# Stacks of q and k moved within SBUF, a bank of PSUM for the row maxima, and two pieces of work moved in a masked cross-attention

**Profiler page.** The page is one execution under the profiler, slowest core; times in us unless marked ns, Lnnn a source line. Parts: engine busy times, 40 slices in busy tenths (PEclk is TensorE's granted clock), DMA queues, the critical chain, the costliest instruction groups (busy, mean ns, idle before and its releaser), DMA issues.

```text
span 443.0 us, 5727 instructions
## 1 busy us (share of the span) xinstructions
PE 390.0 (88%) x2018; PEld 217.5 (49%) x2018; DVE 301.8 (68%) x557; ACT 234.9 (53%) x464; POOL 91.8 (21%) x65
## 2 busy tenths in 40 slices
PE   8899999947976796697888999889999999999993
PEld 7686899426854576583312222323245443444341
DVE  4788885699888889545999998781243553644344
ACT  3855445696434567341177888686833434334330
POOL 5028750000006787320450000050000000000000
PEclk9999999985999999999999999999999999999998
DMA  7955000000000500045154000000211111111200
GB/s 234 235 134 191 1 1 1 0 0 2 0 1 26 164 1 3 0 139 142 36 147 112 2 1 3 1 2 1 65 32 24 49 24 49 31 41 25 71 0 24
DMA packets 24449, 22.32 MB, mean 50 GB/s; under 512 B 9519, under 2 KB 18869, under 8 KB 24421
## 3 DMA queue, kind: packets, MB, share of 16 engines
q1 hardware_dynamic: 23592, 21.34, 18.0%
q0 software_dynamic: 160, 0.39, 0.3%
q10 hardware_dynamic: 669, 0.23, 0.2%
HBM read 18.12 MB, written 3.70 MB: 49 GB/s over the span
## 4 chain that ended last, share of the span: by engine, by line
PE 56%; DVE 24%; POOL 8%; ACT 4%; issue 3%; DMA 3%; SPq 1%; POOLq 0%; DVEq 0%; ACTq 0%
PE ps L1238 13%; PE ps L1249 13%; DVE nm L1683 6%; PE ps L1044 5%; PE ps L1142 4%; POOL reg L513 3%; PE ps L997 3%; PE ps L1130 3%; POOL reg L484 3%; PE ps L1031 2%; DVE reg L1436 2%; PE ps L925 2%; PE ps L1119 1%; DMA qk_stacks<-reg 1%; PE ps L1053 1%
## 5 line engine op out<-in xcount | busy, mean ns | idle before, releaser
L1683 DVE TENSOR_REDUCE nm<-ps 128x2 f32<-128x1024 f32 x64 | 75.6, 1219 | 11.9 <-PE ps L1119 11.6
L777 ACT ACTIVATE reg<-ps 128x512 f32<-128x512 f32 x128 | 68.9, 602 | 21.0 <-PE ps L1130 20.2
L1768 DVE TENSOR_TENSOR reg<-reg,ffnT 128x512 f32<-128x512 f32 x64 | 42.9, 691 | 47.7 <-ACT reg L821 35.4
L821 ACT ACTIVATE reg<-ps,cols 128x512 f32<-128x512 f32 x64 | 43.6, 687 | 59.2 <-PE ps L1238 59.2
L1238 PE MATMUL ps<-xT,wreg 128*128 128x512 f32 x128 | 61.9, 609 | 0.0
L1249 PE MATMUL ps<-reg,wreg 128*128 128x512 f32 x128 | 57.8, 594 | 0.0
L1130 PE MATMUL ps<-prep,Kst 50*128 50x512 bf16 x128 | 38.2, 383 | 3.6 <-DMA prep<-mrow 2.7
L484 POOL TENSOR_TENSOR reg<-reg,sr 128x1232 f32<-128x1232 f32 x16 | 35.9, 2249 | 21.7 <-DVE sr L1447 12.9
L1044 PE MATMUL ps<-vreg,reg 128*128 128x128 f32 x320 | 38.3, 275 | 0.0
L1249 PEld LDWEIGHTS ps<-reg,wreg 128*128 128x128 f32 x128 | 23.8, 190 | 29.3 <-issue 27.8
L1044 PEld LDWEIGHTS ps<-vreg,reg 128*128 128x128 f32 x320 | 37.0, 192 | 0.7 <-issue 0.7
(11 more groups left out here) (204 smaller groups left out, 561.4 us busy)
## 6 DMA issues: line engine op xcount, KB each, us to landing
ffnT<-probs_d SPq DMA_DIRECT2D x16, 256.0 KB, 3.2
wreg<-in_L_ffn_w SPq DMA_DIRECT2D x1, 2048.0 KB, 8.8
qk_stacks<-reg SPq DMA_DIRECT2D x8, 192.0 KB, 2.9
prep<-qk_stacks SPq DMA_DIRECT2D x6, 192.0 KB, 3.8
Kst<-qk_stacks SPq DMA_DIRECT2D x6, 192.0 KB, 4.7
wreg<-in_L_xattn_w_q SPq DMA_DIRECT2D x2, 512.0 KB, 6.6
wreg<-in_L_xattn_w_k SPq DMA_DIRECT2D x2, 512.0 KB, 7.7
wreg<-in_L_xattn_w_v SPq DMA_DIRECT2D x2, 512.0 KB, 8.0
```

The source lines that it names most:

```text
L777: act.activation(Eb[:, n % NE, :], ps[:, e_bank("scores", n), :], ACT.Exp, scale=SH ** -0.5)\
L821: act.activation(hT[:, y % 2, c, :], ps[:, 2 + n % 2, :], ACT.Relu, bias=cols[:, y % E * EC + c:y % E * EC + c + 1]).then_inc(m_relu, 1)
L1683: dve.tensor_reduce(nm[:, it % 2, 2 * p:2 * p + 2, t], ps[:, bank:bank + 2, :], AX.X, ALU.max, negate=True).then_inc(a_max, 1)
L1768: dve.tensor_tensor(hT[:, y % 2, c, :], hT[:, y % 2, c, :], pbc[:, y % PB], ALU.mult).then_inc(m_scaled, 1)
```

**Timings so far.**

| what | value |
|---|---|
| median of 3 runs | 448.42 us (444.75 to 450.2) |
| profiled execution | 444.86 us, span 443.0 us, granted clock 0.978 |
| busy share | TensorE 88%, VectorE 68%, ScalarE 53%, GpSimd 21% |
| chain that ended last, share of the span | TensorE 56%, VectorE 24%, GpSimd 8%, ScalarE 4%, issue 3%, DMA 3% |
| masked tile: GpSimd addition, normalization | 2.59 us, 2.25 us |
| masked tile: VectorE mask product, maxima, shift, sums, reciprocal | 1.43, 1.43, 1.04, 1.02, 0.25 us |
| six part stores issued by SyncE from 191.81 us | 3.97 us |
| last output product of the masked stage, from 194.62 us | 2.40 us |
| stack loads, 192 KB each, to landing | 3.8 us (q), 4.7 us (k) |

**Computes.**

```python
x = x + tanh(g_xattn[0]) * L0_xattn(layernorm(x), ctx, ctx)
x = x + tanh(g_ffn[0]) * L0_ffn(layernorm(x))               # quantized gate, up, down
x = x + tanh(g_xattn[1]) * L1_xattn(ctx, layernorm(x), mask)
x = x + tanh(g_ffn[1]) * L1_ffn(layernorm(x))

def L1_xattn(key, query, mask):     # x (2, 512, 128), 16 heads of 64, 77 keys
    score = einsum('bnid,bnkd->bnik', q, k) / sqrt_d
    score = score * m + NEG * (1.0 - m)
    attn = softmax(score, axis=-1)
    out = einsum('bnij,bnjk->bnik', attn, v)
    return einsum('bnlj,njk->blk', out, w_o)

def L1_ffn(x):                      # 16 heads of 8, 512 rows, 8 experts
    x = conv(x); q, k, v = split(x @ wqkv.T + bqkv, 3)
    scores = einsum('bhqd,bhkd->bhqk', q, k) / sqrt(8)
    ...
    return layernorm(x + moe_out, ln2_g, ln2_b)
```

**Change tried.** Each slot of a stack is now written by a move of its own from the parts' tile in SBUF straight into the stack's tile (24 moves of 64 KB for a batch instead of 12 stores and 8 or 12 loads); the moves are issued by SyncE, GpSimd and ScalarE, and the first score of a batch waits for all of them. In the masked stage VectorE copies the 11 maxima of a tile into bank 7 of PSUM and reads them there in the shift; the two waits between the shift and GpSimd's addition and normalization go. The output products of that stage use bank 6 alone, so each waits for the residual of the tile before. The Newton step of the layernorm for the second batch stands ahead of the first mask product, and the remaining weight pieces stand behind tile 3's scores instead of tile 2's.

```diff
-        LOADS = [((0,), (1,), (2, 3)), ((0, 1), (2, 3))]
-        stacked = [{quads[0]: sem(f"stacked{b}{quads[0]}") for quads in LOADS[b]} for b in range(B)]
+        pool_out = [sem(f"pool_out{b}") for b in range(B)]
...
-        LATER = {0: (VO1_JOBS + 1,), 1: (VO1_JOBS + 2,), 2: range(VO1_JOBS + 3, len(JOBS))}
+        LATER = {0: (VO1_JOBS + 1,), 1: (VO1_JOBS + 2,), 3: range(VO1_JOBS + 3, len(JOBS))}
...
+        def out_bank(u):
+            return 6 if u >= T else 6 + u % 2
...
         def part_store(eng, b, q, n, done=None):
...
             for h in range(2):
-                dst = stack_d[b, q, h].rearrange("(s d) (g t) -> (d g) s t", d=SH, g=SG)
-                src = parts[HALF * h:HALF * (h + 1), n, q, :].unsqueeze(1)
-                eng.dma_start(dst[:, slots[0]:slots[-1] + 1:step], src.to_broadcast([HALF, len(slots), S]))\
-                   .then_inc(done or parts_out[b], 16)
-        def stack_load(eng, b, q, quads):
...
+                src = parts[HALF * h:HALF * (h + 1), n, q, :]
+                for slot in slots:
+                    row = HALF * h + SH * slot
+                    eng.dma_start((Qst, Kst)[q][row:row + SH, b].rearrange("d g t -> d (g t)"), src).then_inc(done or parts_out[b], 16)
...
-            for q, n in ((0, 0), (1, 0), (0, 1)):
-                sp.wait_ge(part[q], n + 1)
-                part_store(sp, 0, q, n)
-            sp.wait_ge(parts_out[0], 16 * 8)
-            sp.wait_ge(pool_out, 16 * 4)
-            for quads in LOADS[0]:
-                for q in range(2):
-                    stack_load(sp, 0, q, quads)
+            for q in range(2):
+                sp.wait_ge(part[q], 1)
+                part_store(sp, 0, q, 0)
             max_row(0)
-            for n in range(3):
-                sp.wait_ge(qk_cut, 2 * n + 1)
-                for q in range(2):
-                    part_store(sp, 1, q, n)
+            sp.wait_ge(qk_cut, 1)
+            for q in range(2):
+                part_store(sp, 1, q, 0)
             max_row(1)
...
             for u in range(T, 2 * T + 1):
-                if u < 2 * T:
-                    pool.wait_ge(cx_sub, u + 1)
                 if u > T:
                     norm(u - 1)
                 if u + 2 < 2 * T:
...
+            pool.wait_ge(qk_cut, 5)
+            for n in (1, 2):
+                for q in range(2):
+                    part_store(pool, 1, q, n, pool_out[1])
...
             cross(1)
+            act.wait_ge(part[0], 2)
+            part_store(act, 0, 0, 1)
             act.wait_ge(part[1], 3)
             part_store(act, 0, 1, 2)
...
-                        if j >= 2:
+                        if l and j:
+                            pe.wait_ge(cx_res, u)
+                        elif j >= 2:
                             pe.wait_ge(cx_res, u - 1)
                         for r in range(RT):
-                            last = pe.matmul(ps[:, 6 + u % 2, 0:D], PT[:, u % 2, r * P:(r + 1) * P], VO[:, b, r, :],
+                            last = pe.matmul(ps[:, out_bank(u), 0:D], PT[:, u % 2, r * P:(r + 1) * P], VO[:, b, r, :],
...
-                if quad in stacked[b] and t == 0 and p == 0:
-                    pe.wait_ge(stacked[b][quad], 16 * 4)
+                if it % QUADS == 0 and t == 0 and p == 0:
+                    pe.wait_ge(parts_out[b], 16 * (12 if b else 18))
+                    pe.wait_ge(pool_out[b], 16 * (12 if b else 6))
...
+                banked = ps[:, 7, 0:DVE_HEADS]
...
                     dve.wait_ge(cx_max, u + 1)
-                    dve.wait_ge(cx_add, min(i + 2, T) if i else 1)
-                    dve.tensor_tensor(src[:, 0:DVE_HEADS], src[:, 0:DVE_HEADS], mx[:, u % 2, 0:DVE_HEADS].unsqueeze(2)
+                    dve.tensor_copy(banked, mx[:, u % 2, 0:DVE_HEADS]).then_inc(cx_banked, 1)
+                    dve.wait_ge(cx_banked, i + 1)
+                    dve.tensor_tensor(src[:, 0:DVE_HEADS], src[:, 0:DVE_HEADS], banked.unsqueeze(2)
                                       .to_broadcast([P, DVE_HEADS, KEYS]), ALU.add).then_inc(cx_sub, 1)
...
                 ln_stats(2, 1, x_sb, TB)
+                ln_newton(2, 1)
                 mask_scores(0)
...
                     if k == 0:
-                        ln_apply(2, 1, x_sb, TB)
+                        ln_apply(2, 1, x_sb, TB, newton=False)
```

More of the change, by code:

```diff
@@ L75, in flamingo_gated_two_layers @@
         probs_d = nc.dram_tensor("probs_d", [B, E, S], F32, kind="Internal").ap()
-        stack_d = nc.dram_tensor("qk_stacks", [B, 2, 2, MROW, SG * S], BF16, kind="Internal").ap()
         x_sb = sb("x_sb", [P, T, D])
@@ L221, in flamingo_gated_two_layers @@
         parts_out = [sem(f"parts_out{b}") for b in range(B)]
-        pool_out = sem("pool_out")
-        LOADS = [((0,), (1,), (2, 3)), ((0, 1), (2, 3))]
-        stacked = [{quads[0]: sem(f"stacked{b}{quads[0]}") for quads in LOADS[b]} for b in range(B)]
+        pool_out = [sem(f"pool_out{b}") for b in range(B)]
         a_mrow = [sem(f"a_max_rows{n}") for n in range(2)]
@@ L239, in flamingo_gated_two_layers @@
         last_gate = sem("last_gate")
+        cx_banked = sem("cx_maxima_in_bank")
         x1_pool = sem("x1_pool")
@@ L256, in tr_bank @@
         def tr_bank(n, b):
-            return CBANK[b][0] if n == 3 else {(0, 0): 2, (1, 1): 6, (2, 0): 3}.get((n, b), 7)
+            return CBANK[b][0] if n == 3 else {(0, 0): 2, (1, 1): 6, (2, 0): 3, (2, 1): 6}.get((n, b), 7)
         JOBS = ([("ctx", 0, 0)] + [("Q", 0, i) for i in range(2)] + [("K", 0, i) for i in range(3)]
@@ L531, in _ @@
             pool.wait_ge(part[1], 2)
-            part_store(pool, 0, 1, 1, pool_out)
+            part_store(pool, 0, 1, 1, pool_out[0])
             pool.wait_ge(part[0], 3)
-            part_store(pool, 0, 0, 2, pool_out)
+            part_store(pool, 0, 0, 2, pool_out[0])
             pool.wait_ge(cx_nrm, 2 * T)
             pool.wait_ge(qk_ev, 2)
-            pool.wait_ge(parts_out[0], 16 * 8)
-            pool.wait_ge(pool_out, 16 * 4)
+            pool.wait_ge(parts_out[0], 16 * 18)
+            pool.wait_ge(pool_out[0], 16 * 6)
             pool.wait_ge(a_cut, 2)
@@ L1371, in ln_newton, with ln_apply @@
                 dve.scalar_tensor_tensor(lnt[:, 4], lnt[:, 5], 1.5, lnt[:, 2], ALU.add, ALU.mult).then_inc(ln_nr, 1)
-            def ln_apply(n, b, src, first):
+            def ln_apply(n, b, src, first, newton=True):
                 k = ln_i(n, b)
                 at = b * TB
-                ln_newton(n, b)
+                if newton:
+                    ln_newton(n, b)
                 dve.wait_ge(ln_nr, 3 * k + 3)
@@ L1453, in residual @@
                     dve.wait_ge(cx_o, u + 1)
-                    dve.scalar_tensor_tensor(x_sb[:, i, :], ps[:, 6 + u % 2, 0:D], tg[:, l:l + 1], x_sb[:, i, :],
+                    dve.scalar_tensor_tensor(x_sb[:, i, :], ps[:, out_bank(u), 0:D], tg[:, l:l + 1], x_sb[:, i, :],
                                              ALU.mult, ALU.add).then_inc(cx_res, 1)
```

**Forecast.** The prediction took a serial chain, with VectorE setting the masked stage's pace and nearly all savings kept: 6.1 - 1.3 + 1.0 = 5.8 us saved, giving 443.0 us, range 436.5 to 448.0.

**Effect.** Slower: a run takes 3.4% more time than it did.

The changed kernel takes 463.02 us (median of 4 runs, 460.62 to 465.22); the kernel before took 448.43 us beside it. The ratio is 1.0339, with an interval of 1.029 to 1.0388: slower by 3.4%. The profiled execution of the changed kernel took 465.22 us, that of the kernel before 444.86 us.

A forecast was written before the change was run, and what follows sets the result against it.

The forecast's parts named there:

- a gain of 1 us: Stacks before the self-attention: without their trip through DRAM, TensorE's 0.97 us wait for them shrinks; gain 1 us.
- SyncE's twelve issues: Moves into the stacks: 12 issues at 0.66 us should land before the second batch's convolution is done; gain 1 us.
- The overlap in the masked stage: Masked cross-attention of layer 1: shift runs beside GpSimd, tile 5.2 to 5.4 instead of 6.02 us; six tiles save 3.6 us.
- The Newton step's 2.5 us: First masked tile: the first Newton product, put ahead of the mask product, meets no GpSimd addition; saves about 2.5 us.
- The single output bank's 1.3 us: End of the masked stage: the last output product waits for the residual before it; costs 1.3 us.
- the forecast's terms: Masked stage: 6.1 us saved by overlap and Newton step, 1.3 us given back by the single output bank.
- a way to end on the other side: Moves into the stacks: into only 8 partitions they are slow, SyncE's last lands 10 us late; about 453 us.

**Why the prediction was wrong.**

The forecast was 443 us, a gain of about 5 us; the measured time was 463.02 us, a loss of 14.6 us.

- **The main cause is that q and k now reach their stacks, the tiles from which the self-attention makes its scores, by moves within SBUF.** The forecast booked them as a gain of 1 us: TensorE had waited only 0.97 us for the stacks, so less travel could only help. With the stacks through DRAM again and all else as changed the kernel took 448.40 us, so the moves cost 14.6 us. The step that failed is that SyncE's twelve issues "should land before that convolution is done", that of the second batch: it priced the issue (12 at 0.66 us) and put at nothing the moves' own transfer and the score's wait for the last of them. In the changed kernel the last move landed 9.54 us after its issue, and TensorE, done with the part of the convolution that stands ahead of the score, waited 3.78 us for it.
- **In the first batch the loss was 7.3 us, and the coarse release makes most of it.** Through DRAM the stacks came quad by quad (four heads each), and the first score needed only the first of them. A move fills a stack's row for all quads, so nothing is ready before the last has landed. With DRAM loads at their old speed and only this wait made as coarse, the kernel lost 7.1 us. The first score stood 14.5 us behind the first store with the loads released quad by quad, 19.6 us with the wait for all loads, and 18.8 us behind the first move. The rest of the loss came behind the wait, where TensorE ran at its 1.2 GHz level (granted clock 0.50 from 212 to 218 us with the weight pieces put back, where the kernel through DRAM kept 1.00).
- **In the second batch the loss was 7.9 us, and a late row of maxima makes most of it.** This row, 8 KB of maxima that the scores of the second quad wait for, was issued among 24 moves of 64 KB, twelve of them ahead of it in SyncE's queue, and landed 8.26 us after its issue instead of about 1.7 us. With all these moves issued by GpSimd it landed after 3.92 us and the kernel took 457.37 instead of 463.02 us. Whether the queue or the shared transfer engines held it is open: the packets of SyncE's moves had ended at most 2.7 us after its issue, and its own ran some 5 us after it, among the last of GpSimd's moves. The order of issue was the same before, twelve stores ahead of that row; but those drained as they were issued, at 171 GB/s from 219.4 to 228.7 us, and the moves did not, at 97 GB/s from 230 to 238 us.
- **The weight pieces were in no term of the sum.** Moved one tile later in ScalarE's order, they are taken out of PSUM behind one more exponential; the first transposes waited 3.20 us for that, VectorE 4.53 us for the transposes, and TensorE fell to its lower clock (0.51 from 152 to 158 us). Putting them back alone gave 458.28 us, 4.7 us less.
- **The overlap in the masked stage was right, its gain a little too large.** A tile was forecast at 5.2 to 5.4 us instead of 6.02 us, six tiles to save 3.6 us; with pieces and stacks put back four tiles took 5.09 to 5.40 us, but the one before them 6.04 us, as VectorE waited 0.88 us for TensorE there, and from the second shift to the last 2.7 us were saved. The shift takes 1.04 us beside GpSimd with its maxima in PSUM as it took alone. The Trainium skill agrees (SBUF — State Buffer, "Who interferes with whom"): a VectorE instruction with two inputs in SBUF contends with a GpSimd instruction that reads SBUF, and one with at most one does not, the 2-port modes excepted.
- **The Newton step's 2.5 us was mis-sized.** The step itself left the critical path, but the four scalings behind it met GpSimd's addition in its place and took 2.52 instead of 1.11 us; with pieces and stacks put back the third mask product came at 135.72 instead of 137.13 us, 1.4 us earlier, not 2.5.
- **The single output bank's 1.3 us was right**: the last output product waited 1.23 us. Not foreseen was that an output product of this stage can run at TensorE's lower clock: in two of the four profiled executions with the weight pieces put back it took 4.47 us, in the other two 2.40 us as before.
- **What the sum was worth without the moves and the late pieces**: 443.12 us measured, against 443.6 us by the forecast's terms (448.4 - 6.1 + 1.3). That the two agree so well is in part luck. The kernel before took 447.1 us beside that run, so the gain was 4.0 us and not the 4.8 us of the terms, and the two gains read from the trace, 2.7 and 1.4 us, are 4.1 and not 6.1 us ahead of the 1.2 us given back. The time was lost in the moves, booked as a gain of 1 us, and in the pieces, not booked at all.

The forecast also named a way to end on the other side: slow moves into 8 rows, the last of SyncE's twelve landing 10 us late, about 453 us. That named the right transfers, but not that the first score waits for the last of them, which by itself delayed it by about 5 us through DRAM as well, and not the second batch, where the same moves delayed a small transfer.

**What to carry to other kernels.**

A transfer is priced by what waits for it, not by the trips it makes: here two trips that released work piece by piece beat one trip that released everything at its end. Before many large moves are issued, look which small, urgent transfer will run among them, and whether they drain as fast as they are issued. When work is moved "one tile later" on one engine, follow the bank it holds: the same program step moved on the engine that empties it too.

**What the runs showed of the hardware that was not expected.**

Moves of 64 KB from 64 rows into 8 rows of SBUF ran at 92 to 105 GB/s with the transfer engines 0.57 to 0.68 busy, where the stores to DRAM ran at 182 GB/s and 0.63 busy. With the pieces put back the mean share was 0.57 from 198 to 206 us, although moves were still to land until 208.4 us. From 215 to 221 us of the run with only the second batch by moves SyncE's moves ran alone, at 85 GB/s and a share of 0.48 (packets, MB, share):

```profile
q1 hardware_dynamic: 551, 0.51, 47.7%
```

Only where moves of SyncE and GpSimd ran together for the second batch did the share reach 0.95 (238 to 244 us), and even there at 105 GB/s. The Trainium skill (DMA: Bandwidth & Descriptors, "Why a DMA increments its semaphore by 16 and not by 1") says that the number of engines of a transfer is the largest one up to 16 that divides the slowest dimension on both sides; for 64 rows into 8 that would be 8 of the 16, an estimate by that rule. The 0.48 of SyncE's moves alone agrees with it. In the packet records each of these moves also has 8 packets of 4 bytes, where each of SyncE's stores in the kernel before has 16. The trace does not name the engines, and no run here tried another row count, so whether the engines or the eight rows themselves set the rate is not shown.

TensorE's clock cost time in places where no instruction had changed. Behind the wait of 3.78 us ahead of the first score the granted clock was 0.55 (213 to 220 us), and behind the wait of 6.93 us ahead of the first product of the second row of maxima 0.54 (248 to 254 us), so that each of these waits cost more than its own length. The clock can also differ with the same instructions in the same order: from 179 to 182 us of the masked stage it was 0.50 in one execution with the weight pieces put back and 1.00 in another, and the same output product took 4.47 and 2.40 us.
